# Normalised rows kept in scratch, a routing chain in pieces, and transposes split around the up matmuls

## What was changed

- While a chunk is normalised for the router, its rows are also stored to a DRAM scratch `xn`. Shared items load them from there, and slots gather from there; the items' own squares, power and normalisation go away.
- The chunk stage transposes through four banks (`tp` and two of `gu`), is unrolled, loads four chunks of `res` ahead, finds the best experts chunk by chunk, and splits the shared weights after its second chunk.
- The rest of the routing chain is cut into pieces (`route_masks`, `route_sums`, `route_addresses`, `route_rest`), called inside the first two items.
- The next item's transposes are issued in two pairs, one after gate and one after up of the first half.

```diff
-        if after is not None:
-            call("norm", Item(n + 1, after, 1 - parity))
-        call("gu", it, 0)
-        if after is not None:
-            call("inputs", Item(n + 1, after, 1 - parity))
+        if first:
+            call("route_masks")
+        for part in range(2):
+            call("gu", it, 0, part)
+            if after is not None:
+                call("inputs", Item(n + 1, after, 1 - parity), part)
+        if first:
+            call("route_sums")
+            call("route_addresses")
         if before is not None:
             call("down", Item(n - 1, before, 1 - parity))
+        if isinstance(n, int) and n == 1:
+            call("route_rest")
         if after:
             call("weights", Item(n + 1, True, 1 - parity))
-        if next_but_one:
-            call("squares", Item(n + 2, True, parity))
-        call("gu", it, 1)
+        for part in range(2):
+            call("gu", it, 1, part)
...
+    ctp = tp + gu[0:2]
...
+        def store_xn(ch):
+            if ch.k < SHARED // 2:
+                sp.wait_ge(ss_done, ch.k + 1)
+                load_res(ch.k + SHARED // 2)
+            sp.wait_ge(c_normed, ch.k + 1)
+            sp.dma_start(xn_v[:, ch.k * ROWS:(ch.k + 1) * ROWS, :], xc[ch.parity][:, :, :])\
+              .then_inc(xn_stored[ch.parity], 16)
...
+        def load_x(n):
+            sp.dma_start(xin[:, :, :], xn_v[:, bass.ds(n * ROWS, ROWS), :]).then_inc(x_loaded, 16)
...
-        def inputs(it):
-            pe.wait_ge(x_normed, it.n + 1)
-            for t in range(ROWS):
+        def inputs(it, part):
+            if it.slot:
+                pe.wait_ge(g_landed, it.n * (16 * ROWS) - (SHARED - 1) * (16 * ROWS))
+            else:
+                pe.wait_ge(x_loaded, it.n * 16 + 16)
+            for t in range(2 * part, 2 * part + 2):
                 pe.wait_ge(x_lo, it.n * 4 + (t + 1))
...
-                    mm = pe.transpose(tp[t % 2][:, c * P:(c + 1) * P], xc[ch.parity][:, t, c * P:(c + 1) * P],
+                    mm = pe.transpose(ctp[t][:, c * P:(c + 1) * P], xc[ch.parity][:, t, c * P:(c + 1) * P],
...
-                pool.indirect_dma_start(xin[:, r, :], None, rows, bass.IndirectOffsetOnAxis(idx4[:, r:r + 1], 0))\
+                pool.indirect_dma_start(xin[:, r, :], None, xn, bass.IndirectOffsetOnAxis(idx4[:, r:r + 1], 0))\
```

More of the change, by code:

```diff
@@ L1683, with __init__, call @@
 class Chunk:
-    def __init__(self, k, parity, pair):
-        self.k, self.parity, self.pair = k, parity, pair
+    def __init__(self, k):
+        self.k, self.parity = k, k % 2
 def chunk_steps(eng, h):
[L1695 to L1700, removed]
-    for name, k in (("squares", 0), ("norm", 0), ("squares", 1)):
[L1703 to L1711, removed]
+    def call(name, k):
+        if name in h and 0 <= k < SHARED:
+            h[name](Chunk(k))
+    for name, k in (("squares", 0), ("norm", 0), ("squares", 1)):
+        call(name, k)
+    for k in range(SHARED + 2):
+        call("norm", k + 1)
+        call("tiles", k)
+        call("squares", k + 2)
+        call("logits", k - 1)
+        call("turned", k - 2)
+        if k == 1 and "weights" in h:
+            h["weights"](Item(0, False, 0))
 def item_segments(eng, h):
@@ L1723, in segment @@
     def segment(n, parity, slots):
-        before, this, after, next_but_one = slots
+        before, this, after = slots
         it = Item(n, this, parity)
-        if after is not None:
-            call("norm", Item(n + 1, after, 1 - parity))
-        call("gu", it, 0)
-        if after is not None:
-            call("inputs", Item(n + 1, after, 1 - parity))
+        first = isinstance(n, int) and n == 0
+        if first:
[7 more added lines that the diff above has]
+            call("route_addresses")
         if before is not None:
             call("down", Item(n - 1, before, 1 - parity))
+        if isinstance(n, int) and n == 1:
+            call("route_rest")
         if after:
             call("weights", Item(n + 1, True, 1 - parity))
-        if next_but_one:
-            call("squares", Item(n + 2, True, parity))
-        call("gu", it, 1)
+        for part in range(2):
+            call("gu", it, 1, part)
     def fixed(n):
[L1741 to L1751, removed]
+        segment(n, n % 2, [None if not 0 <= k < ITEMS else k >= SHARED for k in range(n - 1, n + 2)])
+    for part in range(2):
+        call("inputs", Item(0, False, 0), part)
+    for n in range(SHARED + 2):
         fixed(n)
@@ L1754, in item_segments @@
     with eng.Fori(0, pairs) as i:
-        segment(i * 2 + (SHARED + 2), 0, [True] * 4)
-        segment(i * 2 + (SHARED + 3), 1, [True] * 4)
+        segment(i * 2 + (SHARED + 2), 0, [True] * 3)
+        segment(i * 2 + (SHARED + 3), 1, [True] * 3)
     for n in range(SHARED + 2 + 2 * pairs, ITEMS):
@@ L1772, in expert_items @@
     xin = m.sb("e_xin", [P, ROWS, D])
-    ss = [m.sb(f"e_ss{n}", [P, ROWS]) for n in range(3)]
+    ss = [m.sb(f"e_ss{n}", [P, ROWS]) for n in range(2)]
     scale = m.sb("e_scale", [P, TT])
@@ L1805, in expert_items @@
     pe_passed = m.sem("e_pe_passed")
-    res_landed = [m.sem(f"e_res_landed{n}") for n in range(2)]
+    res_landed = [m.sem(f"e_res_landed{n}") for n in range(SHARED // 2)]
     ss_done = m.sem("e_ss_done")
@@ L1820, in expert_items @@
     rt = m.sem("e_rt")
+    topped = m.sem("e_topped")
+    rt_addr = m.sem("e_rt_addr")
+    rt_read = m.sem("e_rt_read")
     rt_mm = m.sem("e_rt_mm")
@@ L1828, in expert_items @@
     idx_copied = m.sem("e_idx_copied")
[L1829 to L1832, removed]
+    xn_stored = [m.sem(f"e_xn_stored{n}") for n in range(2)]
+    x_loaded = m.sem("e_x_loaded")
     g_landed = m.sem("e_g_landed")
@@ L1864, in _, with load_res @@
         h3_v = h3.rearrange("b (t p) d -> p (b t) d", p=P)
[L1866 to L1877, removed]
+        xn_v = xn.rearrange("(t p) d -> p t d", p=P)
+        def load_res(k):
+            sp.dma_start(res[:, k * ROWS:(k + 1) * ROWS, :], h3_v[:, k * ROWS:(k + 1) * ROWS, :])\
+              .then_inc(res_landed[k % (SHARED // 2)], 16)
+        for k in range(SHARED // 2):
+            load_res(k)
+            if k == 1:
+                sp.dma_start(wraw[:, :], w_in[E]).then_inc(raw_landed, 16)
+        def store_xn(ch):
[5 more added lines that the diff above has]
+              .then_inc(xn_stored[ch.parity], 16)
+        chunk_steps(sp, {"norm": store_xn})
+        def load_x(n):
+            sp.dma_start(xin[:, :, :], xn_v[:, bass.ds(n * ROWS, ROWS), :]).then_inc(x_loaded, 16)
+        sp.wait_ge(c_t, (SHARED - 1) * ROWS + 2)
+        sp.wait_ge(xn_stored[0], 16 * (SHARED // 2))
+        load_x(0)
+        sp.wait_ge(xn_stored[1], 16 * (SHARED // 2))
         def load_w(j, s):
@@ L1890, in after_weights, with after_inputs, route_rest @@
         def after_weights(it):
[L1891 to L1894, removed]
+            if isinstance(it.n, int) and it.n == ITEMS - 1:
                 return
             load_w(it.j + 1, it.n + 1 - SHARED)
-        item_segments(sp, {"down": after_down, "weights": after_weights})
+        def after_inputs(it, part):
+            if part == 0 or it.slot or isinstance(it.n, int) and it.n == SHARED - 1:
+                return
+            sp.wait_ge(t_ready, it.n * 4 + 4)
+            load_x(it.n + 1)
+        def route_rest():
+            sp.wait_ge(rt_done, 1)
+            load_w(1, 0)
+        item_segments(sp, {"inputs": after_inputs, "down": after_down, "route_rest": route_rest,
+                           "weights": after_weights})
         sp.wait_ge(y_stored, 16 * SLOTS)
@@ L1917, in logits @@
         def logits(ch):
-            pe.wait_ge(c_lo, ch.k * ROWS + (ROWS + 2))
+            pe.wait_ge(c_lo, ch.k * ROWS + 2 * ROWS)
             pe.wait_ge(lt_read, ch.k + 1)
@@ L1933, in _, with route_sums @@
         chunk_steps(pe, {"tiles": tiles, "logits": logits, "turned": turned})
[L1934 to L1937, removed]
-        def inputs(it):
-            pe.wait_ge(x_normed, it.n + 1)
-            for t in range(ROWS):
+        def route_sums():
+            pe.wait_ge(rt_mm, 1)
+            flat = mm_[:, :, :].rearrange("p t e -> p (t e)")
+            pe.matmul(dn[0][:, 0:TT * E], tri[:, 0, :], flat, start=True, stop=True)
+            pe.matmul(dn[1][:, 0:TT * E], tri[:, 1, :], flat, start=True, stop=True).then_inc(rt_pe, 1)
+        def inputs(it, part):
[4 more added lines that the diff above has]
+            for t in range(2 * part, 2 * part + 2):
                 pe.wait_ge(x_lo, it.n * 4 + (t + 1))
@@ L1945, in inputs, with gate_up @@
                 mm.then_inc(t_ready, 1)
-        def gate_up(it, f):
-            if f == 0:
+        def gate_up(it, f, k):
+            if f == 0 and k == 0:
                 pe.wait_ge(x_lo, it.n * 4 + 6)
                 pe.wait_ge(w_lo, it.j * 3 + 2)
[L1951 to L1957, removed]
+            if k == 0:
+                pe.wait_ge(mul_done, it.n * 2 + (f + 1))
```

(194 more changed lines are left out.)

56 lines of the change are left out of this document (11 added, 45 removed).

## The program it belongs to

```python
h = _rmsnorm(x, rms_weight)
ht = h.reshape(-1, d)                       # 4096 x 512
probs = jax.nn.softmax(ht @ router_w, axis=-1)
topv, topi = jax.lax.top_k(probs, 2)
topv = topv / jnp.sum(topv, axis=-1, keepdims=True)
g = jnp.einsum('td,edf->tef', ht, w_gate)   # 8 experts, f = 256
u = jnp.einsum('td,edf->tef', ht, w_up)
eo = jnp.einsum('tef,efd->ted', jax.nn.silu(g) * u, w_down)
moe = jnp.einsum('te,ted->td', w_dense, eo)
sh = jax.nn.silu(ht @ sw_gate) * (ht @ sw_up) @ sw_down
out = _layernorm(x + moe + sh)
```

## Baseline

| | us |
|---|---|
| median of 3 runs | 3578.44 |
| lowest, highest | 3575.04, 3580.21 |
| profiled execution, its own time | 3572.54 |
| its span | 3570.5 |
| TensorE busy (matmul) | 2948.6 (83%) |
| VectorE busy | 2584.9 (72%) |
| ScalarE busy | 1577.0 (44%) |
| GpSimd busy | 959.7 (27%) |

### Profiler output for the unedited kernel

The page is one execution under the profiler, slowest core; times in us unless marked ns, Lnnn a source line. Parts: engine busy times, 40 slices in busy tenths (PEclk is TensorE's granted clock), DMA queues, the critical chain, the costliest instruction groups (busy, mean ns, idle before and its releaser), DMA issues. The chain is left out here.

```text
span 3570.5 us, 58942 instructions
## 1 busy us (share of the span) xinstructions
PE 2948.6 (83%) x18910; PEld 2546.8 (71%) x18926; DVE 2584.9 (72%) x6815; ACT 1577.0 (44%) x4548; POOL 959.7 (27%) x1195
## 2 busy tenths in 40 slices
PE   4767999999999999999769888898855898898830
PEld 4767888888888888888657777777733777777720
DVE  9976777777777777777667788778746556666635
ACT  5533444444444444444345666656643234444412
POOL 0002333333333333333222222222212512222145
PEclk9999999999999999999979999999967999999965
DMA  2221000000000000000100000000031024444445
GB/s 84 80 84 38 19 18 18 18 10 14 14 18 18 18 18 18 18 18 18 57 13 25 13 25 25 25 25 13 19 108 40 1 64 172 164 164 172 157 131 186
DMA packets 121378, 190.81 MB, mean 53 GB/s; under 512 B 74865, under 2 KB 77554, under 8 KB 115090
## 3 DMA queue, kind: packets, MB, share of 16 engines
q1 hardware_dynamic: 106642, 147.96, 12.5%
q0 software_dynamic: 14592, 41.04, 4.2%
HBM read 131.22 MB, written 57.75 MB: 53 GB/s over the span
## 5 line engine op out<-in xcount | busy, mean ns | idle before, releaser
L835 POOL TENSOR_TENSOR turn<-turn 128x256 f32<-128x256 f32 x272 | 200.9, 738 | 795.2 <-DVE turn L900 795.2
L430 PE MATMUL proj<-xTh,wqh 128*128 128x256 f32 x1024 | 298.0, 291 | 0.0
L432 PE MATMUL proj<-xTh,wql 128*128 128x256 f32 x1024 | 289.3, 283 | 0.0
L431 PE MATMUL proj<-xTl,wqh 128*128 128x256 f32 x1024 | 289.3, 282 | 0.0
L990 DVE TENSOR_SCALAR prob<-prob,inv 128x128 f32<-128x128 f32 (+1 forms) x512 | 254.2, 536 | 9.1
L430 PE MATMUL acc<-woh,oTh 128*128 128x512 f32 x512 | 226.3, 442 | 41.6 <-DVE oTl L980 37.4
L797 ACT ACTIVATE oTh<-oTp 128x256 fp32r<-128x256 f32 x256 | 98.4, 384 | 346.1 <-PE oTp L432 346.1
L971 DVE CUSTOM_DVE_ANT_0 prob<-sc,mask 128x128 f32<-128x128 f32 (+1 forms) x512 | 161.9, 353 | 121.5 <-PE sc L432 120.1
L1421 ACT ACTIVATE b_prob<-b_prob,b_mx 128x128 f32<-128x128 f32 (+1 forms) x512 | 227.1, 447 | 34.1 <-DVE b_mx L1599 32.7
L802 ACT ACTIVATE prob<-prob,mx 128x128 f32<-128x128 f32 (+1 forms) x512 | 226.8, 446 | 27.5 <-DVE mx L971 27.5
L840 POOL TENSOR_TENSOR ql<-turn,qh 128x256 fp32r<-128x256 f32 x240 | 177.1, 738 | 133.7 <-ACT qh L773 133.7
(11 more groups left out here) (375 smaller groups left out, 9936.7 us busy)
## 6 DMA issues: line engine op xcount, KB each, us to landing
e_wraw<-in_wexp SPq DMA_DIRECT2D x24, 1536.0 KB, 6.6
ys<-e_yb SPq DMA_DIRECT2D x23, 1024.0 KB, 5.3
h<-kout SPq DMA_DIRECT2D x16, 512.0 KB, 4.0
xs<-h SPq DMA_DIRECT2D x32, 256.0 KB, 3.2
res<-h SPq DMA_DIRECT2D x32, 256.0 KB, 3.8
h<-res SPq DMA_DIRECT2D x16, 512.0 KB, 2.8
b_x<-h SPq DMA_DIRECT2D x16, 512.0 KB, 4.0
h<-b_y SPq DMA_DIRECT2D x16, 512.0 KB, 3.1
```

What stands on the lines that cost most here:

```text
L430: pe.matmul(out, lhs[0], rhs[0], start=start, stop=False)
L431: pe.matmul(out, lhs[0], rhs[1], start=False, stop=False)
L432: return pe.matmul(out, lhs[1], rhs[0], start=False, stop=stop)
L835: pool.tensor_tensor(a, a, b, ALU.add).then_inc(rope_sum, 1)
```

## Measured

The edit saved 3.4% of the run time.

The new kernel takes 3456.03 us (median of 4 runs, 3454.31 to 3459.26) against 3579.32 us before (median of 4, 3575.04 to 3588.61): ratio 0.9655, 95% interval 0.9637 to 0.9673, so 123 us less. The experiments further down were timed beside seven other runs of the kernel before (median 3574.23 us), so each is compared with the new kernel in two ways, by medians and by the ratio to the kernel before.

What follows compares the result with a forecast made beforehand. The prediction took TensorE to set the pace in the expert part. Its terms, 55 + 10 + 25 - 5 + 7 = 92 us off 3578 us, gave 3486 us; it said 3488 us, range 3458 to 3522 us.

Steps and rivals of the forecast that it cites:

- The chunks, forecast 7 us: Router chunks, 84 us with TensorE busy 53: four banks and earlier scores shorten them, stores and weight split enter; 7 us gained.
- Slots, forecast 55 us: 23 expert slots: both waits around the transposes go, net 2.4 us per slot, 55 us in all.
- the give-back: In each slot, VectorE comes later to the down banks: an estimated 0.8 us lost.
- The pace: In each slot, the slower matmuls right after the transposes' gap: some 0.4 us gained.
- TensorE sets the pace: Expert part: an item is 72 matmuls and 16 transposes on TensorE, and no engine is as full.
- Shared items, forecast 10 us: The eight shared items, said to have the same break in TensorE's matmuls as a slot: 10 us gained.
- the chain's cost in the first items, forecast 5 us: First two items: chained VectorE work of the routing chain, moved there, returns 5 us.
- the same break: Shared items: matmuls said to break around the transposes as in a slot, where the break is 5.9 us.
- The gap ahead of the items, forecast 25 us: 34 us between router chunks and first gate matmuls: routing chain leaves, weight split and first rows ready early; about 25 us go.
- The rival, gathers landing late, 3612 us: Slots: contention puts gather landing at 19 us, each slot waits 5.4 us, 124 us in all; slower overall given 0.03.

## Review

### Why the prediction was wrong

The direction and the largest terms were right, yet the forecast of 92 us saved (the sum gives 3486 us, the forecast said 3488) fell short of the 123 us measured, and 3456 us lies just under the range of 3458 to 3522 us. The main cause of the gain is what was forecast: TensorE no longer stands idle around each item's transposes, because the rows arrive normalised and the up matmuls run while the first pair is evicted. Over 22 slots its idle time fell from 52.0 to 8.9 us and a slot from 21.5 to 18.9 us. The main cause of the miss is the stage of the router's chunks, forecast to gain 7 us and measured at 21.3 us: 14 of the 29 us that the forecast lacks against the 121 us added up from the profiles; the slots lack 7 us, the shared items with the chain in them 5 us, the gap 2 us.

**The chunks, forecast 7 us, measured 21.3 us** (83.7 to 62.5 us). This is the step that failed: "Four banks and earlier scores shorten them, but 8.4 MB of stores and the weight split enter: 7 us gained". It was a guess without a chain of waits behind it. In the kernel before, a chunk took 10.0 us, with TensorE busy for only 53.2 of 83.7 us, since two banks made a loop: the second pair of transposes waited for VectorE to empty the first pair's banks, VectorE came to that only after it had normalised the next chunk, and both the scores that VectorE needed and the squares of a later chunk stood behind those transposes. Two banks put back into the new kernel gave 3480 us, a stage of 91.2 us and 10.4 us from one chunk to the next; with four banks it is 62.5 us and 6.2 us. So four banks are worth 29 us of the stage. The rest of the change costs this stage some 7.5 us (91.2 against 83.7 us, both with two banks). The stores, the weight split and the early search for the best experts are all in that figure and were not run apart; in the new kernel the third chunk's normalisation waits 5.6 us for a store.

**Slots, forecast 55 us, measured 62 us (58.6 over 22, 3.8 in the last).** The forecast took away 2.8 us of waits per slot, gave back 0.8 us for VectorE's later reads of the down banks, and added 0.4 us for slow matmuls behind the gap. The waits net of the give-back came out right (2.0 us forecast, 1.96 us measured) by two errors that cancel, which is luck: idle time per slot was 2.36 us and not 2.8, and 0.40 us came back and not 0.8. The pace was too small a term: busy time for the same matmuls fell by 15.5 us, 0.7 us a slot. Waits and pace were read from a single slot, and slots differ: in two of nine in a row the granted clock fell, in seven not. With the transposes put back behind gate and up, and all else new, the kernel took 3502 us: with rows that arrive ready, the place alone carries 46 us, while the busy time stays at 407.8 us, so the pace is the stored rows' share. With the split alone on the old kernel it took 3627 us, 50 us slower than before. There the transposes wait 2.7 to 3.6 us for rows that ScalarE, GpSimd and VectorE are still normalising, and the up matmuls, now behind that wait, take up to 4.4 us, at a lower granted clock, where the new kernel needs 2.9 us. So the stored normalised rows are what makes the split pay. It also corrects the forecast's start, "TensorE sets the pace": in the old slots the loop from the last transpose over gather, squares, power and normalisation back to the next transposes already held TensorE up, by 0.5 to 1.4 us in seven slots of nine.

**Shared items, forecast 10 us, and the chain's cost in the first items, forecast 5 us.** Net 5 us was forecast and 10.5 us measured, as the stretch holds both. The forecast said "the same break" as in a slot, but its own 2.4 us an item would have made 19 us of the eight, and the break was not the same: in the old shared items TensorE waited only for the first pair's eviction (13.8 us over the stretch), not for rows. The 10 us is near the mark without a reason. The chain's 5 us was not found: the stretch took 118.4 us with the chain inside and 120.3 us with the chain put back ahead of the items, though the latter holds a wait of 2.1 us for rows to land, so a cost of about a microsecond is not excluded. VectorE runs 8 us of chained work there in one go, but it has that room; one pair of transposes waits 1.2 us. The forecast charged busy time of an engine that did not set the pace.

**The gap ahead of the items, forecast 25 us, measured 27.3 us** (31.8 to 4.5 us). Right. With the routing chain back in the gap the kernel took 3467 us and the gap was 14.4 us longer. The other 12.9 us are not shown by a run, but the old gap's trace fits: there VectorE spent 6.7 us on the search for the best experts, 3.4 us on the weight split and 2.7 us on the first rows, all of which is now done inside the chunks but for the last 0.9 us of the search.

**The rival, gathers landing late, 3612 us.** It did not come: landing took 3.7 us at the median and 5.6 at most, and TensorE never waited for it.

The Trainium skill has two places that bear on this. In "PSUM — Partial Sum Buffer", "Summary: rules for kernel authors", it advises that reading PSUM while a matmul runs should target a different bank: here the up matmuls fill `gu` while both engines read `tp`, and TensorE's wait for that read went from 1.42 us to none. In "TensorE: Matmul & The Clock Gate", "Part 4: PE-mode transpose", it says that transposes do not count as busy for the clock in the way matmuls do. The traces here do not bear out that they count for nothing. With the transposes put back behind gate and up, TensorE ran no matmul for 3.85 us in a slot (8 transposes, 1.96 us idle, 8 transposes), and in none of nine slots in a row did the clock fall: the next matmul took 0.48 us. With the split alone on the old kernel it ran none for 3.6 us and more (2.7 to 3.6 us idle, then 8 transposes), and in six of seven slots in a row matmuls of 0.63 us followed; the granted clock there, read in one of them, was 0.50, the lower of its two levels (1.2 GHz of 2.4). So a break of 3.85 us with 16 transposes in it left the clock alone where one of 3.6 us with 8 did not.

### What to carry to other kernels

When an operand's preparation is a chain over several engines, do it once, store the result, and only then move its consumer earlier; here the move alone cost 50 us, and the same move was worth 46 us once the rows came ready. Where no engine of a stage is near full, follow one chain of waits through a whole period before pricing a buffer: the loop's length, not any busy time, is what another pair of banks takes away. Read a wait from several periods and not from one. Small chained work moved under another engine's matmuls costs only what that engine then waits for, which here was close to nothing.

### What the runs showed of the hardware

- The same 72 matmuls of a slot cost TensorE 19.2 us of busy time per slot (transposes included) at a mean granted clock of 0.97, 18.5 us at 1.00 and 20.0 us at 0.94. A wait of 1.96 us between two pairs of transposes left the clock at 1.00 in nine slots of nine; waits of 2.7 to 3.6 us ahead of the first pair were followed by matmuls of 0.63 us in six slots of seven. In the kernel before, with about 2.4 us of waits in two parts, it was two slots of nine.
- Transposes slow down with the clock as matmuls do: one of 128x128 f32 took 0.27 us at a granted clock of 1.00 and 0.47 us at 0.50.
- A store can hold up the engine that filled its buffer: while the new chunk stage's first 23 us kept the DMA engines fully busy (share 1.04) at 398 GB/s, the third chunk's normalisation waited 5.6 us for a store to leave. Loads of 1 MB (`res`) landed in 12.6 us at the median in that stage, and stores of 1 MB in 4.8 to 5.9 us against 4.4 us in the slots.
- The untouched program ahead of the expert part ended at a time that varied by 13 us between the profiled executions of these kernels (its last store was issued at 2625.7 us at the earliest, 2638.5 us at the latest; 2627.5 us before, 2633.2 us in the new kernel), so stretches between events say more than spans.
